# Low part on VectorE, reciprocal as a logarithm and an exponential on ScalarE, and another order of the units

**Trace summary.** How to read it: one execution, slowest core, us unless ns; L and a number is a source line. 1 busy time by engine, 2 the same in 40 slices (tenths; PEclk the granted TensorE clock), 3 DMA queues, 4 the chain that set the end, 5 groups by cost and what they waited for, 6 DMA issues and landing times. The chain is left out here.

```text
span 641.1 us, 42151 instructions; the slowest of 8 cores (639.0 to 641.1 us)
## 1 busy us (share of the span) xinstructions
PE 569.9 (89%) x19201; PEld 523.9 (82%) x19201; DVE 576.0 (90%) x524; ACT 459.5 (72%) x643; POOL 537.3 (84%) x277
## 2 busy tenths in 40 slices
PE   0863177899999999999999999999999999999997
PEld 0563146899999999999999999999999999999985
DVE  2877874899999999999999999999999999999986
ACT  0001005888888888888888888888888888888883
POOL 9002003899999999999999999999999999999993
PEclk9976677999999999999999999999999999999999
DMA  8999920001333333333333333311111111000013
GB/s 236 330 324 322 326 90 1 1 1 50 100 101 100 100 101 101 100 101 101 100 100 101 101 100 101 100 51 51 51 50 50 51 50 50 37 39 38 38 75 128
DMA packets 13276, 64.85 MB, mean 101 GB/s; under 512 B 1472, under 2 KB 3392, under 8 KB 13248
## 3 DMA queue, kind: packets, MB, share of 16 engines
q1 hardware_dynamic: 13248, 64.56, 31.2%
HBM read 38.86 MB, written 25.69 MB: 101 GB/s over the span
## 5 line engine op out<-in xcount | busy, mean ns | idle before, releaser
L317 POOL TENSOR_TENSOR att<-expd,rden 128x1568 f32<-128x1568 f32 x63 | 223.0, 3540 | 0.0
L735 DVE RECIPROCAL rden<-den 128x392 f32<-128x392 f32 x64 | 166.6, 2603 | 12.1 <-POOL den L310 5.5
L283 POOL TENSOR_TENSOR xn_low<-pixels,xn_high 128x784 fp32r<-128x784 f32 x64 | 119.0, 1860 | 42.5 <-ACT xn_high L343 42.5
L303 POOL TENSOR_TENSOR half<-expd 128x784 f32<-128x784 f32 x64 | 120.9, 1889 | 8.9 <-ACT expd L410 8.7
L529 PE MATMUL ps_scores<-queries,keys 32*64 32x49 f32 x8448 | 103.7, 232 | 22.7 <-issue 10.8
L720 DVE TENSOR_REDUCE smax<-ps_scores 128x392 f32<-128x1568 f32 x64 | 113.8, 1778 | 10.8 <-PE ps_scores L529 10.8
L529 PEld LDWEIGHTS ps_scores<-queries,keys 32*64 32x64 f32 x8448 | 96.9, 133 | 31.1 <-issue 31.1
L727 DVE TENSOR_TENSOR expd<-smax,ps_scores 128x1568 f32<-128x1568 f32 x64 | 114.4, 1787 | 2.2
L539 PEld LDWEIGHTS ps_out<-att,values 49*32 49x32 f32 x7936 | 78.6, 105 | 23.9 <-issue 23.9
L410 ACT ACTIVATE expd<-expd 128x1568 f32<-128x1568 f32 x64 | 96.2, 1503 | 0.8 <-DVE expd L727 0.8
L539 PE MATMUL ps_out<-att,values 49*32 49x49 f32 x7936 | 85.6, 213 | 5.8 <-issue 4.3
(11 more groups left out here) (81 smaller groups left out, 975.0 us busy)
## 6 DMA issues: line engine op xcount, KB each, us to landing
pixels<-x SPq DMA_DIRECT2D x47, 784.0 KB, 19.5
out<-pixels SPq DMA_DIRECT2D x30, 784.0 KB, 5.0
out<-pixels SPq DMA_DIRECT2D x8, 196.0 KB, 2.1
pixels<-x SPq DMA_DIRECT2D x4, 196.0 KB, 21.2
w_qkv<-w_qkv_t SPq DMA_DIRECT2D x1, 192.0 KB, 8.7
w_proj<-w_proj_t SPq DMA_DIRECT2D x1, 64.0 KB, 8.7
group<-group_mean SPq DMA_DIRECT2D x1, 64.0 KB, 8.9
```

The costliest lines, as they stand in the source:

```text
L283: pool.tensor_tensor(xn_low[:, u % RING, :], unit_pixels(u), plain(xn_high[:, u % RING, :]), ALU.subtract).then_inc(s_low, 1)
L303: pool.tensor_tensor(half[:, :, :], a[:, 0:2, :], a[:, 2:4, :], ALU.add).then_inc(s_half, 1)
L317: pool.tensor_tensor(att[:, u % RING, :, :], expd[:, u % EXPS, :, :], rden[:, u % 2, :].unsqueeze(1).broadcast_to([P, NH, PN]), ALU.mult). ...
L735: dve.reciprocal(rden[:, u % 2, :], den[:, u % 2, :]).then_inc(s_r, 1)
```

**Timings so far.**

- device time, median of 3 runs: 641.5 us (640.97 to 687.8)
- the profiled execution, span of its slowest core: 641.1 us
- cores of the profiled execution: 639.0 to 641.1 us, granted TensorE clock 0.965 to 0.971
- PE (TensorE matmul) busy: 569.9 us, 89% of the span
- PEld (TensorE weight load) busy: 523.9 us, 82%
- DVE (VectorE) busy: 576.0 us, 90%
- ACT (ScalarE) busy: 459.5 us, 72%
- POOL (GpSimd) busy: 537.3 us, 84%
- weight load of a score matmul, 32x64 (L529): 133 ns mean, x8448
- weight load of an attention matmul, 49x32 (L539): 105 ns mean, x7936
- copy of keys or queries, ACT 128x392 with bias (L378, L371): 589 and 588 ns mean
- low part of the attended values, DVE 128x784 (L746), 300 to 400 us: 911 ns mean

**Task.**

```python
g = x.reshape(B, 32, 4, H, W)                     # group norm, 32 groups of 4 channels
n = (g - mean(g)) / sqrt(var(g) + 1e-5)           # over channels of the group and all pixels
q, k, v = split(w_qkv @ n)                        # per pixel, 128 -> 3 x 128, 4 heads of 32
scores = einsum('bnhd,bmhd->bnmh', q, k) * 32 ** -0.5   # in each 7x7 window: 49 x 49
attn = softmax(scores, axis=-1)                   # over the 4 heads
out = w_proj @ einsum('bnmh,bmhd->bnhd', attn, v)
return x + out
```

**Change tried.**

- The low part of the pixels moves from GpSimd to VectorE, and is taken of centred pixels (pixel minus group mean) by one `scalar_tensor_tensor`. The high part on ScalarE is an Identity with the mean as bias in place of a Copy. With the mean gone from the tokens, queries and keys have no bias: their copies out of PSUM are Copy without a bias operand, and the two bias matmuls are gone. The scale goes into `w_values`.
- The reciprocal of the denominator (`rden`) moves from VectorE, one `reciprocal`, to ScalarE: Ln, then Exp with scale -1.
- On TensorE the first queries and keys are followed by both halves of the projection of four units back, attention (now three units back) stands between second queries and second keys, the first values stand ahead of the scores and the second behind them, one unit back in place of two.
- A score matmul loads 49 keys in place of 64, so the tile's pad rows aren't written; they are cleared once by `clear_scores`.
- The last units: only the last two have output banks of their own, in the score banks; all use the three fp32r passes. VectorE sums the last unit's denominator.
- The orders of the stages on ScalarE, GpSimd and VectorE are changed as shown; the statistics are aggregated early over 22 strips in place of 26.

```diff
 # ScalarE
-                act.activation(xn_high[:, u % RING, :], unit_pixels(u), ACT.Copy).then_inc(s_xh, 1)
+                act.activation(xn_high[:, u % RING, :], unit_pixels(u), ACT.Identity,
+                               bias=minus_mean[:, :]).then_inc(s_xh, 1)
+            act.preload_act_table_set("natural_log_exp_and_others")
...
                 act.activation(queries[:, u % RING, o * TOK:(o + 1) * TOK], ps[:, 0:TOK],
-                               ACT.Identity, bias=bias[:, 0:1]).then_inc(copied, 1)
+                               ACT.Copy).then_inc(copied, 1)
...
+            def log_of_denominator(u):
+                act.wait_ge(s_den, u + 1)
+                act.activation(rden[:, u % 2, :], den[:, u % 2, :], ACT.Ln).then_inc(s_ln, 1)
+            def reciprocal(u):
+                act.wait_ge(s_ln, u + 1)
+                act.activation(rden[:, u % 2, :], rden[:, u % 2, :], ACT.Exp,
+                               scale=-1.0).then_inc(s_r, 1)
...
-            steps([(copy_first_k, 0), (copy_first_q, 0), (copy_second_q, 0), (copy_second_k, 0),
-                   (normalise, -2), (copy_attended, -4), (next_high_part, 2), (exp, -1),
-                   (copy_first_v, -2), (copy_second_v, -2)], NUNIT - 1)
+            steps([(reciprocal, -4), (copy_second_k, -2), (copy_attended, -5), (copy_first_v, -3),
+                   (exp, -3), (copy_second_v, -3), (next_high_part, 0), (copy_first_k, -1),
+                   (centre, -1), (copy_first_q, -1), (copy_second_q, -1), (log_of_denominator, -3)], 65)
 # GpSimd
-            def low_part(u):
-                pool.wait_ge(s_xh, u + 1)
-                pool.tensor_tensor(xn_low[:, u % RING, :], unit_pixels(u), plain(xn_high[:, u % RING, :]),
-                                   ALU.subtract).then_inc(s_low, 1)
-            steps([(sum_halves, -2), (sum_heads, -2), (next_low_part, 1), (normalise_attention, -3)])
+            steps([(normalise_attention, -1), (sum_halves, 0), (sum_heads, 0)], 62)
 # VectorE
+            def low_part(u):
+                dve.wait_ge(s_xh, u + 1)
+                dve.scalar_tensor_tensor(xn_low[:, u % RING, :], unit_pixels(u), minus_mean[:, :],
+                                         plain(xn_high[:, u % RING, :]), ALU.add,
+                                         ALU.subtract).then_inc(s_low, 1)
-            def reciprocal(u):
-                dve.wait_ge(s_den, u + 1)
-                dve.reciprocal(rden[:, u % 2, :], den[:, u % 2, :]).then_inc(s_r, 1)
-            steps([(add_first_residual, -5), (add_second_residual, -5), (reciprocal, -2),
-                   (low_of_attended, -4), (max_of_heads, 0), (subtract_max, 0)])
+            steps([(subtract_max, -2), (next_low_part, 0), (low_of_attended, -4), (max_of_heads, -1),
+                   (add_first_residual, -4), (add_second_residual, -4)], 64)
 # TensorE
-                            mm = pe.matmul(ps_s[j * HALF:(j + 1) * HALF, h, a * N:(a + 1) * N],
-                                           keys[rows, u % RING, t:t + HALF],
+                            mm = pe.matmul(ps_s[j * HALF:j * HALF + N, h, a * N:(a + 1) * N],
+                                           keys[rows, u % RING, t:t + N],
                                            queries[rows, u % RING, t:t + N], start=True, stop=True)
-            def step(turn, t):
-                first_k(t)
-                first_q(t)
-                with pe.If(turn >= ATTEND_FROM):
-                    project_second(t - 5)
-                second_q(t)
-                second_k(t)
-                with pe.If(turn >= ATTEND_FROM):
-                    attend(t - 4)
-                scores(t)
-                with pe.If(turn >= VALUES_FROM):
-                    first_v(t - 2)
-                    second_v(t - 2)
-                    project_first(t - 4)
+            def even_unit(turn):
+                first_k(0)
+                with pe.If(turn >= 2):
+                    project_first(0 - PROJECT_BEHIND)
+                    project_second(0 - PROJECT_BEHIND)
+                first_q(0)
+                second_q(0)
+                with pe.If(turn >= 2):
+                    attend(0 - ATTEND_BEHIND)
+                second_k(0)
+                with pe.If(turn >= 1):
+                    banks_read(s_q_copied[1])
+                    first_v(0 - VALUES_BEHIND)
+                scores(0)
+                with pe.If(turn >= 1):
+                    second_v(0 - VALUES_BEHIND)
...
+            project_first(NUNIT - 4)
+            project_second(NUNIT - 4)
+            attend(NUNIT - 3)
...
+            attend(NUNIT - 1)
+            project_first(NUNIT - 1)
+            project_second(NUNIT - 1)
```

**After the run.** Run time went up by 0.55%.

The changed kernel takes 644.85 us (median of 5 runs, 644.14 to 645.55) against 641.5 us before: ratio 1.0055, 95% interval 1.0041 to 1.0068. The prediction was 606 us. The change makes the kernel slower by half a per cent. In the profiled executions the slowest core took 643.7 us after and 641.1 us before.

A forecast was written before the change was run, and what follows sets the result against it. The prediction took TensorE to become the limit, ScalarE's copies close behind, at 7.75 us a unit for 8.28. That is 33 us over 63 units, with a level start and some 2 us gained at the end: 606 us, range 592 to 624.

The forecast's parts named there:

- a unit would fall from 8.28 to 7.75 us: Steady loop: with TensorE the limit, a unit takes 7.75 us for 8.28, 33 us over 63 units.
- a gap of 0.32 us ahead of the attention: TensorE's unit before: the 0.32 us gap lies right behind VectorE's residual additions, so VectorE paces the loop with GpSimd.
- the 0.12 us that was forecast: TensorE's scores: narrower score weights save about 0.1-0.15 us a unit.
- the forecast of 7.8: TensorE's unit: 8.28 us less the gap and the saving of narrower score weights gives 7.8 us.
- 0.52 us each for logarithm and exponential: ScalarE: each of the two added operations over 392 elements costs an estimated 0.52 us, 1.04 us together.
- 0.1 us less for a copy without bias: ScalarE: each of four copies of queries and keys loses its bias and 0.1 us, 0.4 us together.
- 0.1 us more for the high part: ScalarE: the high part gains a bias and costs 0.1 us more a unit.
- The feared reload of ScalarE's function table: Strongest way to end slower: over a microsecond per change, over 9.5 us a unit, some 720 us; slower overall 0.03.
- some 7.4 forecast: ScalarE's unit: 7.14+1.04-0.4+0.1 = 7.9 us, some 7.4 real as starts lie closer than durations say, plus new waits.
- VectorE's 6.6 us: VectorE's unit: loses the 2.60 us reciprocal, gains a low part of some 0.9 us, about 6.6 us; no longer binds.
- GpSimd's 6.5 us: GpSimd's unit: loses 1.86 us, leaving 6.5 us; no longer binds.
- forecast level and 2 us shorter: Start stays level; end gains some 2 us, as the last unit's denominator and reciprocal no longer queue.

**Why the prediction was wrong.**

**The main cause.** TensorE could not run faster. The forecast was that a unit would fall from 8.28 to 7.75 us once VectorE and GpSimd had room, 33 us over the loop. It fell to 8.20 us, 4.7 us over 59 units. In the kernel before, three engines stood at nearly one level: with VectorE's reciprocal and GpSimd's low part cut to a fraction and TensorE's order left alone, the unit went only from 8.28 to 8.20 us and the kernel from 641.5 to 636.9 us. With one of the three passes of queries and keys left out of the kernel before, 0.71 us of TensorE's time a unit, nothing moved (642.2 us), as GpSimd, busy for 49.53 of 50 us, then held. The change took 1.3 us a unit off VectorE's busy time and 1.4 off GpSimd's, and this bought only the distance to the third engine, less than 0.1 us.

**The step that failed.** The forecast took TensorE's unit to be 8.28 us less a gap of 0.32 us ahead of the attention, which it blamed on VectorE's residual additions because they ended just before it. The gap is TensorE's own, or nearly: 0.06 us of it went, not 0.32. Here are the residuals and the attention behind them in the kernel before, then GpSimd's normalisation, the residuals and the attention in the kernel after:

```profile
357.55 1.04 DVE L740 TENSOR_TENSOR pixels<-ps_out,pixels 128x392 f32<-128x392 f32 x2
...
358.70 1.27 PEld L539 LDWEIGHTS ps_out<-att,values 49*32 49x32 f32 x128 [0.32 <-issue]
```

```profile
350.17 3.95 POOL L281 TENSOR_TENSOR att<-expd,rden 128x1568 f32<-128x1568 f32 x1 [1.30 <-ACT rden L374]
...
354.92 1.10 DVE L697 TENSOR_TENSOR pixels<-ps_out,pixels 128x392 f32<-128x392 f32 x2 [0.38 <-PE ps_out L518]
...
356.54 1.25 PEld L504 LDWEIGHTS ps_out<-att,values 49*32 49x32 f32 x128 [0.26 <-issue]
```

In the kernel before the residuals end 0.11 us ahead of the attention's first weight load. In the kernel after they end at 356.02 us and the attention's input at 354.12 us, and the first weight load starts only at 356.54 us, after a gap of 0.26 us. In the kernel before with VectorE relieved and 28% idle the gap was 0.26 us too. That the profile put this gap down to "issue" (the engine waited for nothing that the profile shows), and not to VectorE, was to be seen beforehand. What makes the gap, the change of matmul kind or the sequencer's own instructions, no run tells.

**The new order gave nothing to TensorE.** The score matmuls, which load 49 keys in place of 64, gained the 0.12 us that was forecast (their weight loads take 1.32 us for 1.44). But with the values split around the scores, their two halves take 2.05 us from start to start in place of 1.78, while the gap of 0.24 us between attention and scores went. There is one gap ahead of the second queries, 0.15 us, where the first keys are copied late. With ScalarE's high part and centred copy cut short that gap went, and the unit was 8.07 us on one core and 8.10 us in the mean, and the kernel took 636.6 us: this is TensorE's own sequence in the new order, against the forecast of 7.8. It also shows how little ScalarE set the pace.

**ScalarE's operations were priced rightly, its unit partly by luck.** Forecast were 0.52 us each for logarithm and exponential, 0.1 us less for a copy without bias, 0.1 us more for the high part; measured 0.54 and 0.53, 0.10 and 0.10. The feared reload of ScalarE's function table between the two did not come (starts 0.58 us apart); what a reload would cost no run shows. ScalarE's busy time is 7.45 us a unit (45.47 of 50 us), beside some 7.4 forecast. But the terms of that forecast add up to 7.9 us, and 0.5 us was then taken off for operations that overlap, though the 7.14 us it began with was a busy time, with its overlaps already counted once. That the measured busy time came out near it is owed in part to a centred copy that got 0.08 us shorter and to operations that follow each other more closely than before. VectorE's 6.6 us was met as well, though 7.95 us (48.01 of 50) less 2.60 plus 0.9 is 6.25: the low part took 1.03 us, the low part of the attended values 0.98 for 0.91, and the rest is less overlap. GpSimd's 6.5 us came out at 6.8, as its normalisation is held up by VectorE's low part for 0.4 us.

**And 7.75 us stood close to another wall.** The forecast had it that GpSimd no longer binds at 6.5 us of work. But the change put the reciprocal on ScalarE between two of GpSimd's own operations: in each unit GpSimd adds up a denominator and then waits for its reciprocal (16.7 us in 13 times, from 300 to 400 us) before it can go on. With a pass of queries and keys left out of the kernel after, the unit fell to 7.82 us, not by the full 0.71 us, as ScalarE's high part and values copy then delayed the first keys. With ScalarE's high part and centred copy cut as well, it was still 7.79 us on six cores: normalisation, two sums, logarithm, exponential and the next normalisation follow each other there without a pause, 7.69 us a turn. So with these cuts a shorter TensorE did not bring the unit below 7.8 us.

**Start and end.** They were forecast level and 2 us shorter. The first unit comes 2.2 us earlier, but the three after it take 4.0 us more, and the end 2.3 us more on the mean core, 4.1 us more between the slowest cores of the two profiles (24.9 for 20.8). This turns a small gain into a loss. At the end TensorE's weight loads pause for 2.1 to 3.1 us, four times, and the granted clock falls: 0.66 from 620 to 630 us and 0.59 from 630 to 640 us, where the kernel before has 1.00 in both (1.00 is the level of 2.4 GHz, 0.5 that of 1.2). An attention takes 1.80 us there, 1.38 at full clock. With seven unused matmuls in three of TensorE's waits at the end the clock stayed at 1.00 from 620 to 630 us, the end shrank from 23.5 to 21.3 us and the kernel took 641.9 us, ratio 1.0008: without the clock lost at the end the change would have been even, and 3.0 of the 3.4 us of loss are that clock. The Trainium skill, TensorE: Matmul & The Clock Gate, "Part 1: The HAM clock gate", has it that an idle array falls to half its clock, and the trace agrees: 0.66 and 0.59 over the two stretches of 10 us with the idle waits, 1.00 and 0.92 where they were filled. That the filling of the pipeline is longer is read from the starts of the units; with ScalarE's high part and centred copy cut short the three units took 21.8 us in place of 23.5 (19.5 before), so that part of it is ScalarE's. The rest was not tried.

**What to carry to other kernels.**

When several engines are over 95% busy in a stretch, the gain of relieving some is bounded by the fullest of the rest, gaps included: add up that engine's work from start to start, and count a gap as removable only if the profile names who ends it, not if something merely ended just before. A cheap test is to cut the suspected operations short in the kernel as it is: here it would have shown 0.7%, not 5%, before anything was rebuilt. Follow a moved operation's result as well: if the engine that makes the input also waits for the output, its own work and the wait add up to a turn that no busy time shows. And look at the end on its own, by the granted clock: waits of 2 to 3 us there cost once as waits and once more as a slower TensorE behind them.

**What the runs showed of the hardware.**

- VectorE's operation with two inputs in SBUF and GpSimd's `tensor_tensor` exclude each other. The low part (`scalar_tensor_tensor`, 128x784) takes 1.03 us when it starts first, and GpSimd's normalisation, started within it, takes 3.94 in place of 3.53 us. Started 0.95 us after the normalisation, it takes 3.42 us, and with 128 of 784 columns still 3.04 us. VectorE's reductions and subtractions, with at most one input in SBUF, took 1.77 to 1.79 us beside the same GpSimd operation as elsewhere, and the reciprocal with its one input took 2.60 us beside GpSimd's work throughout. The Trainium skill, SBUF — State Buffer, "SBUF: two separate sides", says so: whichever of the two starts first holds the shared ports for the whole instruction. The trace agrees.
- So less work can cost time: with logarithm and exponential over 49 of 392 columns the reciprocal came sooner, GpSimd went first, and the kernel took 680.7 us in place of 644.9. With ScalarE's high part and centred copy and one pass on TensorE cut instead, two of eight cores fell into this order and six did not (683.4 and 666.6 us against 611.6 to 615.3).
- On ScalarE an Identity with a bias operand takes 0.1 us more than a Copy without: 0.59 for 0.49 us over 392 elements out of PSUM, 0.94 for 0.85 us over 784 in SBUF. Whether the bias or the function costs it was not taken apart.
